# First attention of a fused AdaLN, attention and ternary FFN kernel: FFN magnitude, rounds, signs and a token load moved

**Profiler page.** How to read it: one execution, slowest core, us unless ns; L and a number is a source line. 1 busy time by engine, 2 the same in 40 slices (tenths; PEclk the granted TensorE clock), 3 DMA queues, 4 the chain that set the end, 5 groups by cost and what they waited for, 6 DMA issues and landing times.

```text
span 1106.9 us, 24395 instructions
## 1 busy us (share of the span) xinstructions
PE 1059.4 (96%) x9463; PEld 669.1 (60%) x9463; DVE 855.8 (77%) x1612; ACT 804.3 (73%) x1370; POOL 556.9 (50%) x367
## 2 busy tenths in 40 slices
PE   8668899999999999999999999999999999999898
PEld 2234566657666665766666566666666566666665
DVE  4777769787887968788786878778787877877656
ACT  4867686868778686877868586786858687684954
POOL 1852290836538092654819274471917446281613
PEclk9879999999999999999999999999999999999999
DMA  9910303131121313122131312103131311212100
GB/s 342 336 36 20 94 9 80 61 77 58 35 68 44 96 44 78 58 43 60 44 97 44 78 59 55 67 28 93 44 77 59 67 56 35 47 39 59 58 20 20
DMA packets 79522, 77.13 MB, mean 70 GB/s; under 512 B 8624, under 2 KB 59952, under 8 KB 78896
## 3 DMA queue, kind: packets, MB, share of 16 engines
q1 hardware_dynamic: 79376, 75.57, 24.3%
q10 hardware_dynamic: 32, 0.01, 0.0%
HBM read 41.85 MB, written 8.40 MB: 45 GB/s over the span
## 4 chain that ended last, share of the span: by engine, by line
PE 88%; DVE 4%; ACT 3%; issue 1%; POOL 1%; DMA 1%; SPq 1%; ACTq 0%; DVEq 0%
PE F L952 10%; PE F L953 10%; PE F L783 10%; PE F L785 9%; PE QB L714 4%; PE QB L715 3%; PE QA L714 3%; PE QB L716 3%; PE QA L715 3%; PE QA L716 3%; PE T L999 3%; PE SB L842 2%; PE SA L842 2%; PE PV L859 2%; PE PV L858 2%; PE PV L857 2%
## 5 line engine op out<-in xcount | busy, mean ns | idle before, releaser
L952 PE MATMUL F<-yT_hi,fc_t 128*128 128x256 f16 x1024 | 227.6, 274 | 0.0
L953 PE MATMUL F<-yT_lo,fc_t 128*128 128x256 f16 x1024 | 227.3, 274 | 0.0
L664 POOL TENSOR_TENSOR rqk<-ssq,half 128x16 f32<-128x16 f32 x64 | 193.4, 3028 | 48.0 <-DVE ssq L1481 48.0
L783 PE MATMUL F<-proj_t,hs 128*128 128x512 f16 x512 | 195.0, 381 | 0.0
L785 PE MATMUL F<-proj_t,hs 128*128 128x512 f16 x512 | 194.8, 380 | 0.0
L633 POOL TENSOR_TENSOR acc<-acc,hg 128x512 f32<-128x512 f32 x96 | 149.8, 1561 | 15.7 <-ACT hg L1118 2.8
L1442 DVE SCALAR_TENSOR_TENSOR hs<-hg,g_inv,hs 128x512 f16<-128x512 f32 x128 | 105.1, 821 | 63.8 <-ACT hs L1123 63.6
L633 POOL TENSOR_TENSOR acc<-hg 128x512 f32<-128x512 f32 x16 | 20.3, 1267 | 210.7 <-ACT hg L1118 197.7
L1118 ACT ACTIVATE hg<-F,g_fc 128x512 f32<-128x512 f32 x128 | 87.3, 682 | 47.1 <-PE F L953 47.1
L640 POOL TENSOR_TENSOR acc<-acc,hq 128x512 f32<-128x512 f32 x90 | 114.0, 1267 | 14.0 <-ACT hq L1189 5.8
L627 POOL TENSOR_TENSOR rs<-var,half 128x1 f32<-128x1 f32 x32 | 17.6, 550 | 201.6 <-DVE var L1310 201.6
(11 more groups left out here) (239 smaller groups left out, 2732.8 us busy)
## 6 DMA issues: line engine op xcount, KB each, us to landing
stk<-qkT SPq DMA_DIRECT2D x128, 128.0 KB, 2.4
xtok<-in_x SPq DMA_DIRECT2D x17, 512.0 KB, 3.9
xT_sb<-in_xT SPq DMA_DIRECT2D x16, 512.0 KB, 3.5
stk<-qkT SPq DMA_DIRECT2D x128, 64.0 KB, 2.1
xres<-in_x SPq DMA_DIRECT2D x15, 512.0 KB, 3.6
out<-xres SPq DMA_DIRECT2D x15, 512.0 KB, 2.8
stk<-in_w_emb SPq DMA_DIRECT2D x4, 512.0 KB, 7.0
fc_t<-in_w_qkv SPq DMA_DIRECT2D x2, 1024.0 KB, 11.2
```

Source lines behind the costliest of these rows:

```text
L664: pool.tensor_tensor(rqk[:, n % 2, :], ssq[:, n % 2, :], half[:, :], ALU.pow).then_inc(rqk_r, 1)
L783: pe.matmul(FB[t][:, :], hs[:, 0, k // 2, col:col + P], proj_t[:, k, :], start=(k == 0), stop=False)
L952: pe.matmul(dst, w, yT_hi[:, k, :], start=(k == 0), stop=False)
L953: mm = pe.matmul(dst, w, yT_lo[:, k, :], start=False, stop=(k == KT - 1))
```

**Old kernel.**

| what | us |
|---|---|
| median of 3 runs (lowest, highest) | 1107.61 (1107.48, 1108.66) |
| profiled execution, its own time | 1108.78 |
| span of the profile | 1106.9 |
| TensorE, VectorE, ScalarE, GpSimd busy | 1059.4, 855.8, 804.3, 556.9 |
| GpSimd: ones row; wo_hi; three rounds | 40.40 to 43.91; 45.77 to 51.14; 54.53 to 60.81 |
| VectorE: 16 row maxima | 43.05 to 52.70 |
| broadcast of the rms row: issue; use | 52.24; 56.46 |
| GpSimd power of the third input's rms | 66.40, 2.69 long |

**Computes.**

```python
scale, shift = split(emb @ W_emb + b_emb)
xn = rms_norm(x, g_norm) * (1.0 + scale) + shift
q, k, v = heads(xn @ W_qkv); q = rms_norm(q, g_q); k = rms_norm(k, g_k)
o = softmax(q @ k.T * d ** -0.5) @ v
y = o + o @ W_out

def ternarize_weights(w):
    gamma = mean(abs(w))
    return sign(round(w / (gamma + EPS))) * gamma
def bitlinear(x, w): return layer_norm_quantized(x) @ ternarize_weights(w).T
x = x + bitlinear(gelu(bitlinear(y, w_fc)), w_proj)
```

**Modification.** The magnitude of w_fc is summed by TensorE and ScalarE at head 9 of iteration -1, and VectorE forms its inverse there. A row of ones that GpSimd wrote into the score operand is now a DMA. GpSimd's three rounds keep their place in its program and now take blocks 2, 3, 0; block 1's round goes from ScalarE to VectorE at head 1, and VectorE's two clippings go one head earlier. ScalarE takes the signs of blocks 2 and 3 around its issue of the maxima row. The token load of the third element is issued behind the copies, its squares go to head 1 and its mean square to head 3. The declarations of the new semaphores and of `total` are left out of the diff.

```diff
@@ -74,7 +74,7 @@
                   14: ("piece", 3), 15: ("heads", 2)}
 FIRST_SQUARE_AT, FIRST_NORM_AT = {0: 0, 1: 1, 3: 2, 5: 3}, {2: 0, 4: 1, 6: 2, 9: 3}
 FIRST_TURN_AT, FIRST_RMS_AT = {4: ("piece", 0), 6: ("piece", 1), 8: ("piece", 2), 10: ("piece", 3)}, 6
-FIRST_MSX_AT, SECOND_MSX_AT = 5, 2
+FIRST_MSX_AT, SECOND_MSX_AT = 5, 3
 TURN_AT = {4: ("piece", 0), 6: ("heads", 0), 7: ("piece", 1), 8: ("rms", 0), 10: ("heads", 1),
            11: ("piece", 2), 12: ("stats", 0), 13: ("piece", 3), 15: ("heads", 2)}
 
...
@@ -92,12 +92,12 @@
 WO_LOW_AT, G_K_AT = 2, 3
 FC_ABS_AT = {1: 0, 3: 1, 5: 2, 7: 3}
 PROJ_ABS_AT, PROJ_ABS_ORDER = {12: 0, 14: 1}, (0, 1, 3, 2)
-DVE_ROUND_AT = {4: (1, 0), 6: (1, 1), 9: (1, 2), 10: (1, 3)}
+DVE_ROUND_AT = {1: (0, 1), 4: (1, 0), 6: (1, 1), 9: (1, 2), 10: (1, 3)}
 DVE_ROUNDS = [DVE_ROUND_AT[h] for h in sorted(DVE_ROUND_AT)]
-POOL_ROUNDS = (0, 2, 3)
-FC_CUT_AT = {4: 0, 6: 1}
-SIGN_AT = {3: (0, 2), 4: (0, 3), 6: (1, 0), 8: (1, 1), 10: (1, 2), 12: (1, 3)}
-SIGNS = [SIGN_AT[h] for h in sorted(SIGN_AT)]
+POOL_ROUNDS = (2, 3, 0)
+FC_CUT_AT = {3: 0, 5: 1}
+SIGN_AT = {6: (1, 0), 8: (1, 1), 10: (1, 2), 12: (1, 3)}
+SIGNS = [(0, 2), (0, 3)] + [SIGN_AT[h] for h in sorted(SIGN_AT)]
 WQ_LOW_UNIT, WQ_LOW_AT = {0: (0, 0, KT), 2: (1, 0, KT // 2)}, {1: (1, KT // 2, KT), 2: (2, 0, KT)}
 WQ_LOW_DONE = (1, 3, 4)
 COLSUM_AT = {8: 0, 10: 1, 12: 2, 14: 3}
...
@@ -537,7 +538,6 @@
                     sp.dma_start(wo_raw.rearrange("p (k n) -> p k n", k=KT),
                                  w_out.rearrange("(k p) n -> p k n", p=P)).then_inc(ld_wo, 16)
                     proj_weights(PROJ_ABS_ORDER)
-                    input_tokens(pre + 1)
                 if att is not None and not first(att):
                     maxima_row(i, att)
                 if last(ffn):
...
@@ -575,11 +575,17 @@
                         for c, lead in ((1, LO_Q), (2, HI_Q)):
                             sp.dma_start(stk[DH * c:DH * c + DH, dst, :, :], qkT[src, :, lead:lead + 3:2, :]
                                          ).then_inc(dma_stk[j], 16)
+                if held(pre):
+                    input_tokens(pre + 1)
+
             iteration(-2)
             for w in range(3):
                 sp.dma_start(wq_raw[w].rearrange("p (k n) -> p k n", k=KT),
                              w_qkv[:, w * D:(w + 1) * D].rearrange("(k p) n -> p k n", p=P)).then_inc(ld_wq[w], 16)
             sp.dma_start(gqk_sb[:, :], g_qk).then_inc(ld_gqk, 16)
+            sp.wait_ge(emb_done, 1)
+            sp.wait_ge(c_row, 1)
+            sp.dma_start(stk[MROW:STACK_ROWS, :, 1, :], mrow[0:HEADS, :]).then_inc(ld_ones, 16)
             iteration(-1)
             for i in range(B + 2):
                 iteration(i)
...
@@ -590,6 +596,7 @@
         def _(pool):
             pool.memset(ones16[:, :], 1.0).then_inc(c_ones16, 1)
             pool.memset(ident[:, :], 0.0).then_inc(c_id, 1)
+            pool.memset(mrow[0:HEADS, :], 1.0).then_inc(c_row, 1)
             pool.wait_ge(c_id, 1)
             pool.affine_select(out=ident[:, :], in_=ident[:, :], compare_op=ALU.not_equal, fill=1.0, base=0,
                                pattern=[[-1, P]], channel_multiplier=1).then_inc(c_pool, 1)
...
@@ -601,11 +608,8 @@
             pool.memset(v_hi[:, :, :, DH:VW], 1.0).then_inc(c_pool, 1)
             pool.wait_ge(c_pool, C_POOL)
             def first_weights():
-                pool.wait_ge(emb_done, 1)
                 pool.wait_ge(rqk_r, 4)
                 pool.wait_ge(rx_r, 2)
-                pool.memset(stk[MROW:STACK_ROWS, :, 1, :], 1.0).then_inc(s_ones, 1)
-                pool.wait_ge(s_ones, 1)
                 pool.wait_ge(ld_wo, 16)
                 for k in range(KT):
                     blk = wo_raw[:, k * D + k * P:k * D + (k + 1) * P]
...
@@ -808,10 +812,11 @@
                         if ffn is not None and live(ffn - 1):
                             pe.wait_ge(res_r, nth(ffn - 1, TT, 1))
                         elif ffn is not None:
-                            pe.wait_ge(s_gam, 3)
+                            pe.wait_ge(s_gam, 2)
                     elif not first(att):
                         pe.wait_ge(max_r, nth(att, HEADS, HPG * g))
                     elif g == 1:
+                        pe.wait_ge(s_gam, 1)
                         pe.wait_ge(qkn_r, 4)
                         pe.wait_ge(unturned, turn(i - 1, ("piece", 3)) + 1)
                     else:
...
@@ -832,7 +837,7 @@
                     if h == 0:
                         pe.wait_ge(dma_m, nth(att, 16, 16))
                         if isinstance(att, int) and att == 0:
-                            pe.wait_ge(s_ones, 1)
+                            pe.wait_ge(ld_ones, 16)
                     used = h - len(score_banks(att))
                     if used < 0:
                         pe.wait_ge(max_r, nth(att, HEADS, HEADS))
...
@@ -961,7 +966,6 @@
                             mm = pe.transpose(T[0:HEADS, t * P:(t + 1) * P], rowmax[:, t, :], ident[:, :])
                         mm.then_inc(turned, 1)
                         if isinstance(i, int) and i == 0:
-                            weight_sums(0)
                             weight_sums(1)
                             keep_busy(PV, 6)
                 if not first(att):
...
@@ -989,6 +993,8 @@
                         values(h - BEHIND)
                     if last(att) and h >= HEADS - 2:
                         keep_busy(SB[0], h - HEADS + 3)
+                    if isinstance(i, int) and i == -1 and h == FIRST_V_AT:
+                        weight_sums(0)
                     if isinstance(i, int) and i == 0 and h in COLSUM_AT:
                         column_sums(COLSUM_AT[h])
                     kind, n = turn_at(i).get(h, (None, 0))
...
@@ -1045,12 +1051,6 @@
                 act.activation(acc[:, :, :].rearrange("p s n -> p (s n)").bitcast(BF16), ffn_raw[w][k], ACT.Abs,
                                accum_out=parts[:, w, k:k + 1]).then_inc(s_abs, 1)
 
-            def rounded(w, k):
-                act.wait_ge(s_thr, 2 * (w + 1))
-                act.wait_ge(s_abs, 4 * w + 4)
-                act.activation(ffn_raw[w][k], ffn_raw[w][k], ACT.Identity, bias=magic[:, 0:1],
-                               scale=inv[:, w:w + 1]).then_inc(s_round, 1)
-
             def signs(w, k):
 
                 if (w, k) in DVE_ROUNDS:
...
@@ -1101,12 +1101,13 @@
                 if isinstance(i, int) and i == 0:
                     magnitudes(1, PROJ_ABS_ORDER[2])
                     magnitudes(1, PROJ_ABS_ORDER[3])
-                if pre is not None and not held(pre):
+                if pre is not None and not held(pre) and not held(qkv):
                     input_squares(pre)
                 if first(att):
+                    signs(0, 2)
                     act.wait_ge(unturned, turn(i, ("max", 0)) + 1)
                     act.dma_start(stk[MROW:MROW + 1, :, 0, :], mrow[0:HEADS, :]).then_inc(dma_m, 16)
-                    rounded(0, 1)
+                    signs(0, 3)
                 if ffn is not None:
                     act.preload_act_table(ACT.Gelu)
                 for n in range(UNITS):
...
@@ -1154,13 +1155,16 @@
                                        ACT.Square, scale=DH ** -0.5).then_inc(qsq_r, 1)
                     if held(qkv) and h == 0:
                         input_hi(qkv)
-                    if held(pre) and h == 0:
+                    if held(pre) and h == 0 or held(qkv) and h == 1:
                         input_squares(pre)
                     if isinstance(i, int) and i == -1 and h in FC_ABS_AT:
                         magnitudes(0, FC_ABS_AT[h])
                     if first(qkv) and h == FIRST_V_AT:
                         value_hi(qkv, 0)
                         value_hi(qkv, 1)
+                        act.wait_ge(s_tot, 1)
+                        act.activation(total[:, :], FB[0][:, 0:4], ACT.Identity, scale=1.0 / (D * F),
+                                       accum_out=gam[:, 0:1]).then_inc(s_gam, 1)
                     kind, n = turn_at(i).get(h, (None, 0))
                     if kind == "piece" and qkv is not None:
                         t, w = PIECES[n]
...
@@ -1202,7 +1206,7 @@
                 act.activation(oT_hi[:, g, :], T[:, 0:N], ACT.Copy).then_inc(ohi_r, 1)
 
             act.preload_act_table(ACT.Exp)
-            run(iteration, lambda: qkv_weights((0,)), nothing, lambda: act.wait_ge(s_gam, 7))
+            run(iteration, lambda: qkv_weights((0,)), nothing, lambda: act.wait_ge(s_gam, 6))
 
 
         @block.vector
...
@@ -1245,23 +1249,18 @@
                 dst = ternary_rows(0, k)
                 if k == 0:
                     dve.wait_ge(wo_h, 2)
-                dve.wait_ge((fc_round, s_round)[k], 1)
+                if k == 0:
+                    dve.wait_ge(fc_round, POOL_ROUNDS.index(0) + 1)
+                else:
+                    dve.wait_ge(s_dround, DVE_ROUNDS.index((0, 1)) + 1)
```

(29 more changed lines are left out.)

**Effect.** New time over old: 0.9981, so close to no change.

The changed kernel takes 1105.70 us (median of 20 runs, 1104.85 to 1107.28) against 1107.51 us for the kernel before (20 runs, 1106.30 to 1109.35). The ratio is 0.9981, with a 95% interval of 0.9975 to 0.9987: faster by 1.8 us, under half of the 3.8 us that were forecast. The profiled execution took 1105.46 us (span 1103.6).

A forecast was written before the change was run, and what follows sets the result against it. A relay, not TensorE, was taken to set the first attention's span. Projection start -2.5 us and the net of signs, squares, round and late power -1.3 us sum to -3.8 us: 1103.8 us predicted, range 1100.3 to 1106.6.

The forecast's parts named there:

- The scaling sheds about 3.3 us of contention when GpSimd's rounds go beside the maxima: First attention, second input: VectorE's 5.02 us scaling beside GpSimd's FFN weight rounds loses about 3.3 us to contention.
- The rounds start near 48 and end before 55: GpSimd, first attention: with early magnitude and ones row (3.51 us) as DMA, rounds run near 48 to before 55.
- Head 0 of the scores stays on TensorE at 57.19: First attention: ScalarE must first take head 0's scores, at 57.19, so not all 4.5 us of earlier scaling counts.
- The projection starts 2.5 us earlier: First attention: after head 0's scores, xn_hi to 60.7 and xn_lo to 62.3, the projection at 64.87 begins about 2.5 earlier.
- The broadcast lands 1 to 2 us earlier: Before the scaling: its broadcast may land 1 to 2 us earlier, with 512 KB of tokens no longer ahead of copies.
- The signs, squares, the round on VectorE and the late power together give 1.3 us: Heads: two 1.9 to 2.0 us signs leave ScalarE; against 1.6 squares, 1.28 round, 1.2 key-power delay, 0.2 inverse: net 1.3.
- The later iterations move along unchanged: After the first attention: later iterations only shift with the earlier start, adding nothing to the -3.8 us sum.
- The rival, a long stretch at low clock that eats the whole lead: Heads 1 to 5, stretched by VectorE work and late power: TensorE at 0.43, not 0.22 us per matmul; 1108.5 us.

The follow-up runs named there:

- the early rounds alone: Kernel before plus early magnitude, ones row as DMA and GpSimd's early rounds only; signs, block 1's round, clippings and token load as before: 1107.28 us, ratio 0.9995.

**Why the prediction was right in its direction and twice too large.**

The main cause of the small gain: taking a 3.51 us memset from GpSimd moved its 5.37 us wo_hi conversion forward onto a 128x4 operation of VectorE (the write of cur_s, just ahead of the row maxima), which was held for 4.58 us to the end of the conversion at 47.4 us; the first maximum began at 45.59 instead of 43.05. Before, VectorE still waited 2.02 us for the broadcast behind the maxima; in the changed kernel the held operation and the maxima are themselves on the chain that ended last. With that operation written behind the scaling of the second input the kernel took 1103.03 us, with the conversion made to wait for it 1103.08 us, against 1105.70 us for the change and 1107.51 us before. The hold costs 2.7 of 4.5 us. The two cures show that the overlap of these two instructions is the cause; what they contend for, no run shows by itself.

- **The scaling sheds about 3.3 us of contention when GpSimd's rounds go beside the maxima.** Right: four operations took 1.66 us instead of 5.02, and each maximum 0.68 us, with GpSimd busy or not, but for the first two behind the held operation. The comparison it came from was misread: at 99.75 in the kernel before GpSimd is not idle but in a 128x16 power (98.36 to 101.26). The price holds all the same, since the next two scalings, at 103.41 with GpSimd idle, take 0.87 us too.
- **The rounds start near 48 and end before 55.** Right: 47.47 to 53.35.
- **Head 0 of the scores stays on TensorE at 57.19.** This is the step that failed. It took the start of the maxima as given but for 0.2 us, and looked for contention only at the operations that the rounds had met in the old trace, not at what wo_hi would meet in its new place. Counted from the first matmul of the maxima, head 0 came at 16.31 us in the changed kernel, 14.09 with the held operation written later, and 14.86 and 15.13 in two traces of before.
- **The projection starts 2.5 us earlier.** It came 2.0 to 2.1 us earlier by that count (20.55 against 22.54 and 22.67), but that nearness is partly luck, as two errors cancel in part: head 0 came about 1.2 to 1.5 us late, and the stretch behind it was 0.9 us shorter than forecast (4.24 and not 5.1 us). With the held operation written later the projection came 4.5 us earlier than in the first trace of before (18.08). The prediction had set xn_hi (1.7 us) and xn_lo (1.6 us) one behind the other, which gives 5.1 us from head 0 to the projection; they overlap operation by operation, and without the hold the whole stretch took 3.99 us.
- **The broadcast lands 1 to 2 us earlier.** It was used at once at 56.26, behind the late row of maxima, so it ended no wait in the change. It counts only once the hold is gone: with the early rounds alone and no hold, VectorE waited 3.05 us for it until 55.97; in the whole change without the hold, 0.91 us until 53.77. By the count from the first matmul it was ready 12.3 us in, against 14.1 and 14.3 in the two traces of before, 2 us earlier.
- **The signs, squares, the round on VectorE and the late power together give 1.3 us.** The net was a count without a sum, so only its size can be judged. Signs, round and clippings moved, with the token load left in place: 1107.28 to 1104.33 us, 2.95 us gained. The token load moved on top of that: 1104.33 to 1105.70 us, 1.4 us lost by the medians, although the traces show only 0.5 us of it up to the next row of maxima (88.36 and 88.84). How large that loss is stays open: the intervals of the two ratios overlap, but six of the eleven executions with the token load in place were faster than all 20 of the whole change. Together 1.6 us; the net was about right, but not its parts: the key power was pushed back by 0.8 us and not 1.2, and the 2.69 us power was itself, by all signs, held work. That power comes 16 times in the kernel before and takes 0.69 us but for this once; the one of 2.69 us (66.40 to 69.09) began just behind a VectorE operation on 128x2048 elements (66.23 to 68.52). In the changed kernel it took 1.69 us, and 0.73 us with the hold gone.
- **The early rounds by themselves** gave 0.2 us (1107.28, ratio 0.9995, interval 0.9986 to 1.0004): the hold took 2.3 us of them (1105.00 without it). Of the 2.1 us by which their projection starts earlier, the rest went in the heads and behind them, in a trace that is the slowest of 11 executions: 70.17 us from the projection to the next row of maxima against 69.51 and 68.43 before, and 973.1 instead of 972.5 us from there on. In the heads that trace shows 8.00 of 8.00 us busy at a granted clock of 0.64 in 80 to 88 us. Why the last stretch is 0.6 us longer was not found; it is so with the hold and without it, in both kernels that keep the two signs in the loop and have the early rounds.
- **The later iterations move along unchanged.** Right for the whole change: 972.6 us from the second row of maxima to the end, 972.5 and 972.6 before.
- **The rival, a long stretch at low clock that eats the whole lead,** did not come in the changed kernel: from the projection to the next row of maxima it took 68.29 us, against 69.51 and 68.43 before, and the granted clock in the four windows of 8 us from 64 to 96 was 0.80, 0.79, 1.00, 1.00 against 0.67, 1.00, 0.90, 0.89 in the first trace of before. 1108.5 us was not reached.

One trace alone would have hidden the miss. The two profiled spans differ by 3.3 us (1106.9 and 1103.6), close to the forecast; the medians by 1.8. The profiled execution of before was 1.3 us over its median, and a second trace of the same kernel, at 1106.68 us, was 1.2 us earlier at the start and 0.95 us shorter from there to the next row of maxima.

The Trainium skill (SBUF — State Buffer, "Who interferes with whom") states the rule that the prediction needed: GpSimd's instruction and a VectorE tensor_scalar in a two-port mode, or a VectorE operation with two SBUF inputs beside a GpSimd instruction that reads SBUF, exclude each other for the whole instruction, while tensor_reduce never contends. The traces agree for GpSimd's work on 128x2048 elements: the write of 128x4 elements ended at 47.40 with the conversion at 47.38, the scaling with two SBUF inputs took 5.0 us beside the rounds and 1.7 us without, and the reductions beside GpSimd's work took 0.68 us each, except the first two behind the held operation. They do not agree for its 128x16 powers, where neither side is held though VectorE's operation starts inside the power. In the changed kernel:

```profile
77.42 2.90 POOL L668 TENSOR_TENSOR rqk<-ssq,half 128x16 f32<-128x16 f32 x1 [3.78 <-DVE ssq L1486]
```

```profile
77.85 1.22 DVE L1256 TENSOR_SCALAR fc_t<-proj_t 128x2048 f16<-128x2048 f32 x1
```

The same VectorE operation takes 1.22 us at 75.20 in the kernel before, with GpSimd idle. There the measurement decides: the hold is to be expected beside GpSimd instructions that stream a large tile, and to be looked up in the trace for small ones.

**What to carry to other kernels.**

When work is taken off GpSimd, all that follows in its program moves forward: lay every long GpSimd instruction at its new time over VectorE's row, and look for the operations that read and write SBUF, the smallest above all, since a 0.16 us write cost 2.7 us here. An operation whose duration in a trace is far above its usual one (2.69 against 0.69 us, 5.02 against 1.7) is held work and not a cost to carry over. The cure is one line, the small operation moved or the long one made to wait for it. And set a term of a few us against the kernel's own spread: two traces of one program differed by 2.1 us, and all of it arose in the first 135 us.

**What the runs showed of the hardware that was not expected.**

- The held 128x4 operation delayed the reductions behind it, which read PSUM, by 2.7 us and not by the whole 4.4 us of the hold: counted from the first matmul, the first began at 3.42 us, against 0.72 in the kernel before. It began at 45.59, the first two ended together with the held operation at 47.41, and the third at 47.46. In the kernel before, where the operation lasted 0.95 us, the starts were not delayed at all (43.05, 43.65); they lie at the same 0.72 us as in the kernel whose conversion waits. So some 1.8 us of later work, three reductions begun, ran beside the held operation. What sets that depth was not tried.
- GpSimd's conversion of 128x2048 elements to float16 took 5.37 us in every trace, its rounds of the same size in float32 1.97 to 1.98 us, and 2.13 to 2.22 us beside the scaling.
- The same program was granted a full TensorE clock in 80 to 96 us in one execution and 0.90 and 0.89 in the two windows of another. In 112 to 120 us it was the other way, 0.69 in the first and 1.00 in the second. From the projection to the next row of maxima the second took 1.1 us longer (69.51 against 68.43 us).
- A 1.22 us operation of VectorE on 128x2048 elements that started 0.43 us after a 128x16 power on GpSimd (2.90 us) was not held and did not lengthen it. Where the power started 0.16 us after VectorE's operation, with the token load put back, it took 3.82 us. GpSimd's 128x2048 conversion, started first, held a 128x4 operation for 4.4 us. What in the GpSimd instruction decides this was not tried.
